# The centring ahead of a row quantisation, as a subtraction of two tensors

## The chip, the cores and the metric

The kernel runs on one core of a Trainium2 chip. The metric is the device time of one execution in microseconds, the median of several runs. A core has five engines with queues of their own: TensorE (PE; its weight loads are shown as PEld), VectorE (DVE), ScalarE (ACT), GpSimd (POOL) and SyncE (SP, which here only issues DMAs). They work at the same time and wait for each other through semaphores.

## The reference, cut to what matters

2048 tokens of 512 values go through two residual blocks. The first normalises a token, routes it by its id to one of four experts (whose matrices all come from the same tensor `ctx_2048`) and adds the expert's output. The second normalises again and runs a feed-forward layer whose activations are rounded to 8 bits and whose weights are rounded to -1, 0 and 1.

```python
x = x + _L0_xattn_ref(_layernorm(x), itok, ctx, ctx, ctx)
x = x + _L0_ffn_ref(_layernorm(x), w1, b1, ln_g, ln_b, w2, b2)
...
g = silu(h @ Wg[e].T); u = h @ Wu[e].T; y = (g * u) @ Wd[e]     # expert e of the token
...
def bitlinear158(x, w, b):
    xq = act_quant(rms_norm(x))        # round(x * 127 / max|x|) of each row, scaled back
    wq = weight_quant(w)
    return jnp.einsum('bsd,od->bso', xq, wq) + b
```

The second layer norm stands just ahead of the first `bitlinear158`. Its mean has to be taken off each row before the row's largest magnitude is known; the factors of the norm and of the rms norm go into the scale of the row.

## The kernel before, in words

The kernel has three stages. A routing stage sorts the tokens by expert into 19 units of 128 rows. Then come the units, and after them a stage that runs the feed-forward layer over 16 tiles of 128 tokens. The rows that leave a unit are scattered to a DRAM tensor `routed` and read back in the order of the tokens, so the last stage begins when the last unit has been scattered, at about 225 us.

The units are a software pipeline written out by hand. `steps` calls the function `step(i, p, ...)` of each engine for i from 0 to 20; the order of the calls in it is the order of that engine's queue, and each engine works through its queue in that order alone. In step i the first product of unit i, the second product of unit i-1 and the second LayerNorm with the quantisation of unit j = i-2 are under way, and so is the first LayerNorm of unit i+2. p is the parity that picks one of two buffers. Six middle steps run in a loop that takes two at a time, and so do four later ones; beside the units, the steps sum up the magnitudes of the feed-forward weights (`add`, on ScalarE), round them (`rnd`, on VectorE, L925), take their signs (`cut`, on ScalarE) and transpose them (`put`, on TensorE, copied out by ScalarE and by VectorE at L868 or L915).

For unit j, VectorE does this in a step, with other units' work in between: x1 is the expert's output plus the residual (L855); the statistics of x1 (bn_stats L862, bn_aggr L872) give the mean and the variance in `mv2`; L877 takes the mean off x1 and writes it to the first 512 columns of `row`; L886 takes the largest magnitude of the row; L891 makes the gated product g of unit i out of two results of ScalarE and TensorE; L901 makes the scale `amr`, for which GpSimd's `rq` is needed; L790 (in `h_full`) writes the normalised rows of unit i+2 and needs GpSimd's `rstd1`; L906 and L910 make the multiplier `qmul`; L918 takes the low half of g (`g_low` in what follows), from which TensorE transposes.

GpSimd does this in the same step: L454 adds a bias to x1 and writes it to the last columns of `row`; L455 copies the indices of the scatter; L458 and L461 make `rq` out of the variance; L430, L432 and L434 make `rstd1` and its product with the mean for unit i+2 (`rstd_one`); L467 waits for `amr`; L470 waits for `qmul` and for the centred row and quantises it in place; L475 waits for `h_full` and for ScalarE's high half (L537), and makes the low half of h; L478 scatters the row by an indirect DMA whose descriptors GpSimd makes. L443, ahead of the units, gathers the rows of x in the same manner.

L877 waits for the mean (`ln2_mv`) and, so that the buffer is free, for the scatter of two units earlier. It counts up `xc_ok`, for which L886, the next x1, the next but one mean and GpSimd's L470 wait.

Of the kernel before, what the change touches and what calls it, by code (L numbers as in the profile page):

```python
# [21 lines left out]
ALU = mybir.AluOpType  # L22
# [3 lines left out]
P = 128  # L26
TOKENS = 4 * 512
D = 512
# [22 lines left out]
def build(nc, x, itok, ctx, w1, b1, ln_g, ln_b, w2, b2, out):  # L51
# [8 lines left out]
    with stack:  # L60
        def sb(name, shape, dt):
            return stack.enter_context(nc.sbuf_tensor(name, shape, dt))

        def sem(name):
            return stack.enter_context(nc.semaphore(name))
# [35 lines left out]
        x1 = sb("x1", [P, D], F32)  # L101
        row = sb("row", [P, 2, ROW], F32)
# [57 lines left out]
        mv2 = sb("mv2", [P, 2, 2], F32)  # L160
# [91 lines left out]
        xc_ok, am_ok, amr_ok, amrec_ok, qmul_ok = (sem(n) for n in ("xc_ok", "am_ok", "amr_ok", "amrec_ok", "qmul_ok"))  # L252
# [44 lines left out]
        def has(j, n=S):  # L297

            return not isinstance(j, int) or 0 <= j < n

        def after(eng, s, v):

            if not isinstance(v, int) or v > 0:
                eng.wait_ge(s, v)
# [360 lines left out]
        def _(dve):  # L665
# [178 lines left out]
            def step(i, p, add=None, mean=False, rnd=None, cut=None, put=None):  # L844
# [28 lines left out]
                if has(j):  # L873

                    dve.wait_ge(ln2_mv, j + 1)
                    after(dve, scattered[p], 8 * (j - p))
                    nc.vector.tensor_scalar(row[:, p, 0:D], x1[:, :], mv2[:, p, 0:1], None, ALU.subtract).then_inc(xc_ok, 1)  # L877
                if isinstance(rnd, int) and rnd == 0:

                    dve.wait_ge(wsum, 1)  # L880
# [38 lines left out]
                if rnd is not None:  # L919
# [3 lines left out]
                    for w in range(2):  # L923
                        piece = raw_piece(w, rnd)
                        nc.vector.tensor_scalar(piece, piece, winv[:, w:w + 1], MAGIC, ALU.mult, ALU.add).then_inc(rounded, 1)  # L925

            steps(dve, step)


# [344 lines left out]
```

## Time and profile before

| | |
|---|---|
| runs shown | 424.08, 421.35, 423.47 us; median 423.47 us |
| profiled execution | span 421.5 us from the first to the last instruction; its time beside the span is not shown |
| busy | PE 315.1 us (75%), DVE 330.0 (78%), ACT 292.2 (69%), POOL 247.6 (59%) |
| L877 | 19 instructions, 25.3 us in all |
| mean granted TensorE clock | 0.919 of full speed |
| the stretch of the units, 84 to 200 us | POOL busy 102 of 116 us, DVE 106, PE clock 1.00 |

A row of the timeline gives the start and the duration in microseconds, the engine, the line, the operation, what it writes and reads with shapes, and in brackets the idle time of the engine just before it with what ended it. The duration of an instruction includes what it waits for inside itself, once its semaphores have let it start. In the chain of waits, "issue" is time in which an engine waited for nothing that the profile shows.

### The profile page before, as it was taken

The numbers are of one execution on the slowest core, as the hardware profiler recorded it, in microseconds if no ns is written. First come the engines' busy times: TensorE is split into PE (matmuls) and PEld (weight loads), VectorE is DVE, ScalarE is ACT, GpSimd is POOL, SyncE is SP. The second block draws the span as 40 slices with busy tenths as digits, with TensorE's granted clock in tenths as the row PEclk, the third lists the DMA queues.
The fourth block names the chain that finished last, engine by engine and source line by source line (L and its number), as shares of the span: only waits on it lengthen the run. The fifth ranks groups of instructions, "written<-read, shape, count | busy, mean of one in ns | idle before, by whom it ended". The sixth has DMA issues, their size and how long they took to land.

```text
span 421.5 us, 7120 instructions
## 1 busy us (share of the span) xinstructions
PE 315.1 (75%) x1951; PEld 155.0 (37%) x1952; DVE 330.0 (78%) x537; ACT 292.2 (69%) x323; POOL 247.6 (59%) x331
## 2 busy tenths in 40 slices
PE   0163696698788888888563938999999999995746
PEld 0162243254334344444331412434444444433232
DVE  5589167398998999889961255999999999998961
ACT  3596353687777567677630497989999999999500
POOL 2388767488888988888761022535554644544440
PEclk9999699699999999999865985999999999997859
DMA  7704998020154112111113310013223140211111
GB/s 251 273 19 137 379 336 362 22 85 1 50 178 172 53 52 99 54 50 50 68 45 75 101 50 0 27 50 101 84 68 116 33 148 15 85 52 50 50 51 50
DMA packets 18841, 41.56 MB, mean 99 GB/s; under 512 B 4336, under 2 KB 4352, under 8 KB 18048
## 3 DMA queue, kind: packets, MB, share of 16 engines
q1 hardware_dynamic: 14480, 27.58, 19.4%
q0 software_dynamic: 4336, 13.67, 9.1%
q8 instruction: 13, 0.21, 0.2%
q14 instruction: 12, 0.10, 0.1%
HBM read 28.60 MB, written 14.19 MB: 102 GB/s over the span
## 4 chain that ended last, share of the span: by engine, by line
issue 24%; PE 20%; POOL 16%; DVE 14%; DMA 14%; ACT 8%; DVEq 1%; POOLq 1%; SPq 1%; ACTq 0%
DMA stage<-in_L_ffn_w_dram 8%; PE ps L1172 7%; PE ps L1205 6%; POOL row L454 3%; DMA stage<-in_ctx_dram 3%; DVE stage L925 2%; DVE stage L945 2%; POOL rstd L432 2%; PE ps L1180 2%; DVE stage L976 2%; ACT L624 2%; POOL routed L478 2%; POOL nmr L434 2%; POOL x_slots L443 2%; DVE x_slots L980 2%
## 5 line engine op out<-in xcount | busy, mean ns | idle before, releaser
L1172 PE MATMUL ps<-halves,stage 128*128 128x512 f16 x256 | 65.0, 399 | 9.2 <-ACT stage L614 7.9
L1100 PE MATMUL ps<-ct,gT 128*128 x228 | 56.8, 402 | 16.5 <-ACT gT L576 16.0
L1100 PE MATMUL ps<-ct,hT 128*128 x228 | 59.2, 399 | 8.3 <-issue 5.5
L1205 PE MATMUL ps<-halves,stage 128*128 128x512 f16 x256 | 60.6, 393 | 5.1 <-DVE stage L945 5.1
L614 ACT ACTIVATE stage<-ps,x_slots 128x1024 f32<-128x1024 f32 x32 | 34.9, 1112 | 21.9 <-PE ps L1180 21.9
L494 POOL TENSOR_SCALAR x_slots<-x_slots 128x1 f32<-128x1 f32 x16 | 12.7, 791 | 50.7 <-ACT stage L630 50.5
L508 POOL TENSOR_SCALAR stage<-stage,x_slots 128x2048 f32<-128x2048 f32 x16 | 31.6, 1972 | 16.8 <-DVE x_slots L992 16.8
L1172 PEld LDWEIGHTS ps<-halves,stage 128*128 128x128 f16 x256 | 23.7, 101 | 41.5 <-issue 18.6
L971 DVE SCALAR_TENSOR_TENSOR stage<-stage,x_slots 128x2048 f32<-128x2048 f32 x16 | 38.5, 2408 | 0.6
L1100 PEld LDWEIGHTS ps<-ct,gT 128*128 128x128 f16 x228 | 23.1, 102 | 43.0 <-issue 23.8
L1205 PEld LDWEIGHTS ps<-halves,stage 128*128 128x128 f16 x256 | 25.0, 101 | 37.3 <-DVE stage L945 8.1
L976 DVE SCALAR_TENSOR_TENSOR stage<-stage,x_slots 128x2048 f32<-128x2048 f32 x16 | 37.5, 2344 | 1.4 <-POOL x_slots L496 1.4
L980 DVE TENSOR_REDUCE x_slots<-stage 128x1 f32<-128x2048 f32 x16 | 36.4, 2278 | 0.0
L1100 PEld LDWEIGHTS ps<-ct,hT 128*128 128x128 f16 x228 | 22.4, 102 | 33.1 <-issue 14.1
L637 ACT ACTIVATE stage<-stage 128x2048 bf16<-128x2048 f32 x16 | 30.6, 1911 | 5.1 <-DVE stage L976 5.1
L443 POOL DMA_INDIRECT x_slots<-in_x_dram,gidx x20 | 24.2, 1209 | 15.9 <-DVE gidx L744 10.3
L630 ACT ACTIVATE stage<-stage,x_slots 128x2048 bf16<-128x2048 f32 x16 | 31.9, 1994 | 0.9 <-DVE x_slots L968 0.3
L624 ACT ACTIVATE stage<-stage 128x2048 f32<-128x2048 f32 x16 | 30.5, 1904 | 0.1
L1198 PE MATMUL ps<-ident,stage 128*128 128x128 f16 x256 | 19.8, 238 | 12.9 <-POOL stage L508 11.5
L588 ACT ACTIVATE g_half<-g 128x512 f16<-128x512 f32 x19 | 12.0, 629 | 21.5 <-DVE g L891 21.4
L891 DVE SCALAR_TENSOR_TENSOR g<-ps,slot_c,silu 128x512 f32<-128x512 f32 x19 | 14.1, 744 | 16.2 <-ACT silu L580 16.2
L877 DVE TENSOR_SCALAR row<-x,mv 128x512 f32<-128x512 f32 x19 | 25.3, 1331 | 1.2
(174 smaller groups left out, 691.5 us busy)
## 6 DMA issues: line engine op xcount, KB each, us to landing
stage<-in_L_ffn_w_dram SPq DMA_DIRECT2D x2, 4096.0 KB, 30.7
x_slots<-routed SPq DMA_DIRECT2D x32, 256.0 KB, 3.0
stage<-in_ctx_dram SPq DMA_DIRECT2D x4, 1024.0 KB, 9.2
out_dram<-x_slots SPq DMA_DIRECT2D x16, 256.0 KB, 2.1
x_slots<-in_L_ffn_ln_g_dram SPq DMA_DIRECT2D x1, 1024.0 KB, 5.1
x_slots<-in_L_ffn_ln_b_dram SPq DMA_DIRECT2D x1, 1024.0 KB, 8.5
x_slots<-in_x_dram,gidx POOLq DMA_INDIRECT x20, 6.3
routed<-row,sidx_now POOLq DMA_INDIRECT x19, 3.5
```

The costliest lines, as they stand in the source:

```text
L443: nc.gpsimd.indirect_dma_start(out=x_slots[:, j * D:(j + 1) * D], out_offset=None, in_=x_rows, in_offset=bass.IndirectOffsetOnAxis(ap=gidx ...
L508: nc.gpsimd.tensor_scalar(q2[p], nrm[p], qmul2[:, p:p + 1], MAGIC + HALF_BITS, ALU.mult, ALU.add).then_inc(q2_ok, 1)
L614: nc.scalar.activation(hid[p][:, part], ps_z[:, part], ACT.Silu, scale=a1[:, bass.ds(t, 1)]).then_inc(act_ok, 1)
L624: nc.scalar.activation(hid[p], hid[p], ACT.Gelu, accum_out=hsum[:, p:p + 1]).then_inc(gelu_ok, 1)
L630: nc.scalar.activation(squares, hid[p], ACT.Square, bias=negmu[:, p:p + 1], accum_out=ssq[:, p:p + 1]).then_inc(ssq_ok, 1)
L637: nc.scalar.activation(squares, nrm[p], ACT.Square, accum_out=ssr[:, p:p + 1]).then_inc(ssr_ok, 1)
L971: nc.vector.scalar_tensor_tensor(nrm[p], hid[p], negmu[:, p:p + 1], g_bc, ALU.add, ALU.mult).then_inc(cen_ok, 1)
L976: nc.vector.scalar_tensor_tensor(nrm[p], nrm[p], rstd3[:, p:p + 1], b_bc, ALU.mult, ALU.add).then_inc(nrm_ok, 1)
L980: nc.vector.tensor_reduce(am2[:, p:p + 1], nrm[p], AX.X, ALU.max, apply_absolute_value=True).then_inc(am2_ok, 1)
L1100: last = nc.tensor.matmul(dst, lhs[:, (a * KD + k) * P:(a * KD + k + 1) * P], ct[:, bass.ds(off + (b * KD + k) * D, D)], start=(n == 0 and ...
L1172: nc.tensor.matmul(ps_z[:, c], q1T[r][:, k * P:(k + 1) * P], w1T[:, k, c], start=(k == 0), stop=False)
L1205: last = nc.tensor.matmul(ps_o[p], q2T[p][:, k * P:(k + 1) * P], w2T[:, k, :], start=(k == 0), stop=(k == KF - 1))
```

## The change

L877 was a `tensor_scalar`: one tensor, x1, and one value for each partition, the mean. It becomes a `tensor_tensor` of x1 and the mean repeated along the row by a stride of zero (`broadcast_to`). Its inputs, its output, its waits, its semaphore and its place in VectorE's queue remain.

```diff
                     dve.wait_ge(ln2_mv, j + 1)
                     after(dve, scattered[p], 8 * (j - p))
-                    nc.vector.tensor_scalar(row[:, p, 0:D], x1[:, :], mv2[:, p, 0:1], None, ALU.subtract).then_inc(xc_ok, 1)
+                    nc.vector.tensor_tensor(row[:, p, 0:D], x1[:, :], mv2[:, p, 0:1].broadcast_to([P, D]),
+                                            ALU.subtract).then_inc(xc_ok, 1)
```

## Rows read from the trace of the kernel before

**Rows 1.** The page: span, and the group of L877 (busy us, mean ns, idle before).
```profile
span 421.5 us, 7120 instructions
...
L877 DVE TENSOR_SCALAR row<-x,mv 128x512 f32<-128x512 f32 x19 | 25.3, 1331 | 1.2
```

**Rows 2.** Single lines: duration in ns (min/median/max), first and last start.
```profile
L796 DVE TENSOR_TENSOR h_half<-h,h_half x2: 693/693/693, 26.2 to 37.8; 128x512 f16<-128x512 f32 x2
...
L470 POOL TENSOR_SCALAR row<-row,qmul x19: 692/961/1542, 65.7 to 220.7; 128x512 f32<-128x512 f32 x19
...
L455 POOL COPY sidx_now<-sidx x19: 177/397/404, 62.1 to 218.4; 128x1 int32 x10, 128x1 int32<-128x1 int32 x9
```

**Rows 3.** VectorE's groups by line and form: busy us, mean ns, idle before.
```profile
L729 DVE TENSOR_TENSOR ct<-halves,pos_r 128x2048 f16<-128x2048 f32 x1 | 2.3, 2293 | 0.0
```

**Rows 4.** The chain of waits, 120 to 160 us: start, us, what.
```profile
123.83 1.27 POOL row L454
...
131.84 1.27 POOL row L454
```

**Rows 5.** The timeline of one step, 123 to 132 us.
```profile
122.70 1.09 POOL L478 DMA_INDIRECT routed<-row,sidx_now  x1 [0.18 <-issue]
...
123.11 2.28 DVE L877 TENSOR_SCALAR row<-x,mv 128x512 f32<-128x512 f32 x1
...
125.04 0.40 POOL L455 COPY sidx_now<-sidx 128x1 int32 x1
...
127.39 0.55 DVE L790 TENSOR_SCALAR h<-x_slots,mv,rstd 128x512 f32 x1 [0.49 <-POOL rstd L432]
...
128.17 0.68 DVE L918 TENSOR_TENSOR g_half<-g,g_half 128x512 f16<-128x512 f32 x1
...
128.45 0.96 POOL L470 TENSOR_SCALAR row<-row,qmul 128x512 f32<-128x512 f32 x1 [0.20 <-DVE qmul L910]
```

**Rows 6.** The timeline of the gathers beside VectorE, 18 to 50 us.
```profile
30.32 2.33 DVE L814 SCALAR_TENSOR_TENSOR halves<-stage,cinv,halves 128x2048 f16<-128x2048 f32 x1
...
33.78 2.34 DVE L814 SCALAR_TENSOR_TENSOR halves<-stage,cinv,halves 128x2048 f16<-128x2048 f32 x1
...
30.45 3.04 POOL L443 DMA_INDIRECT x_slots<-in_x_dram,gidx  x1 [0.31 <-issue]
...
33.79 0.95 POOL L443 DMA_INDIRECT x_slots<-in_x_dram,gidx  x1 [0.31 <-issue]
```

**Rows 7.** The timeline of two other steps, around 99 and 148 us.
```profile
99.29 2.06 DVE L877 TENSOR_SCALAR row<-x,mv 128x512 f32<-128x512 f32 x1
...
99.79 1.27 POOL L454 TENSOR_TENSOR row<-x,b_bc 128x512 f32<-128x512 f32 x1
...
148.82 1.62 DVE L877 TENSOR_SCALAR row<-x,mv 128x512 f32<-128x512 f32 x1
...
148.86 1.28 POOL L454 TENSOR_TENSOR row<-x,b_bc 128x512 f32<-128x512 f32 x1
```

**Rows 8.** The timeline of a step with weight rounding, 159 to 163 us.
```profile
159.19 0.49 DVE L877 TENSOR_SCALAR row<-x,mv 128x512 f32<-128x512 f32 x1
159.32 0.41 POOL L458 TENSOR_SCALAR ve<-mv 128x1 f32<-128x1 f32 x1 [0.37 <-DVE mv L872]
...
161.41 0.55 DVE L790 TENSOR_SCALAR h<-x_slots,mv,rstd 128x512 f32<-128x512 f32 x1 [0.23 <-POOL rstd L432]
```

**Rows 9.** Single rows of the timeline, at 75, 86 and 202 us.
```profile
75.56 1.06 ACT L602 ACTIVATE wq<-stage 128x1024 f16<-128x1024 f32 x1 [8.56 <-DMA stage<-in_L_ffn_w_dram]
...
86.55 0.75 DVE L891 SCALAR_TENSOR_TENSOR g<-ps,slot_c,silu 128x512 f32<-128x512 f32 x1 [0.27 <-ACT silu L580]
...
202.71 1.28 POOL L454 TENSOR_TENSOR row<-x,b_bc 128x512 f32<-128x512 f32 x1
```

**Rows 10.** The chain of waits at the last units, 190 to 226 us.
```profile
203.01 1.28 DVE row L877
...
218.58 0.50 DVE row L877
```

## The prediction

> **What bounds the kernel now.** I read the page first: the span is 421.5 us [rows 1]. The runs shown have a median of 423.47 us (421.35 to 424.08); the profiled execution's time outside its span is not shown, so I make the sum on the span and add the difference to the median.
>
> The changed line, L877, runs 19 times, once in each unit, between 62 and 219 us; nothing after 225 us is touched except by starting earlier or later. Its group takes 25.3 us, 1331 ns in the mean [rows 1], but single ones take from 0.49 to 2.28 us [rows 5, 8]: for one shape, that spread is waiting inside the instruction. The timeline of one step shows for what [rows 5]. L877 starts at 123.11 while GpSimd issues the scatter L478 (122.70 to 123.79), and it ends at 125.39, 0.29 us after GpSimd's addition L454 (123.83 to 125.10) [rows 4]. It had to let both pass. GpSimd then pays too: its one-column copy L455 takes 0.40 us and ends 0.05 after L877; where L877 isn't beside it, it takes 0.18 (its shortest is 177 ns) [rows 2, 5].
>
> The question is who sets the pace of a step. The chain of waits in that stretch goes through GpSimd's queue: L454 is its longest piece and comes round every 8.01 us [rows 4]. VectorE sits idle 0.49 us before its h_full L790 until rstd comes from L432, which stands behind L454 on GpSimd's queue; amrec, qmul and g_low L918 stand behind L790 in VectorE's queue, and GpSimd's L470 starts 0.20 us late, on qmul [rows 5]. So everything that GpSimd waits for in a step is released by GpSimd's own rstd, not by the end of L877. The 1.6 us that L877 wastes lies in front of an idle gap that remains anyway.
>
> **The change part by part.** *The instruction alone.* Removed: 19 scalar subtractions of 0.49 us undisturbed. Added: 19 subtractions of two tensors, f32, 128x512. The nearest row is L796, two f32 tensors in SBUF of this length: 693 ns; a broadcast operand costs nothing extra in L729, 2293 ns for 2048 elements with both operands broadcast, about one element per 1.07 ns [rows 2, 3]. I take 0.69: +0.20 us each. The bounds are the 0.68 of L918 and, if the broadcast took two reads an element, some 1.2 (0.69 plus 512 times 1.07 ns), which L729 speaks against.
>
> By the Trainium skill (VectorE: DVE Perf Modes, "The perf-mode tier table") an f32 tensor_scalar in SBUF runs at twice the rate of an f32 tensor_tensor; the 486 and 693 ns agree. By that rule alone, 19 times 0.2, the kernel would be 3.9 us slower.
>
> *Whom it waits for.* The new form reads two tensors from SBUF and is no longer the fast form. Two pairs of rows show how such an instruction (L814: two large SBUF tensors) stands beside GpSimd's indirect DMA L443 [rows 6]. At 30.45 the gather starts 0.13 us after L814, is held until L814's end (32.65) and lasts 3.04. At 33.79 it starts together with L814 (0.01 behind) and needs 0.95, while L814 needs its usual 2.34: neither holds the other. So the indirect DMA needs what L814 holds only at its very start. The new L877 starts 0.41 us or more after L478's start, so I let both run undisturbed. Against GpSimd's additions it does contend: L470 beside L918 (two SBUF tensors, ends 128.85) ends 0.56 us after it, where it takes 0.69 alone [rows 2, 5]; so a held GpSimd instruction has 0.13 us of its start behind it when released, and by the same reckoning L877 (0.49 alone, 0.29 after release) has 0.20.
>
> *Steps where L877 starts 0.41 to 0.47 after L478* (91.12, 107.09, 123.11, 131.13, 139.13; one shown): the new form would end at 123.11 + 0.69 = 123.80, before L454 starts at 123.83. L455 goes back to 0.18 or 0.19, so GpSimd gains 0.21 each: 5 x 0.21 = 1.05 us off. The 1.6 us that VectorE gains goes into its wait for rstd.
> *Two steps with 0.62 instead* (99.29, 115.30) [rows 7]: it ends at 99.98, L454 starts at 99.79 and needs its operands 0.13 later, at 99.92; it loses 0.06 and L455 gains 0.21: 2 x 0.15 = 0.30 off.
> *The step at 148.82* [rows 7]: both start within 0.04 us. If L454 goes first, L877 ends 0.49 after 150.14, at 150.63, and L455 waits for that, 0.2 later than now; if L877 does, L454 loses 0.43 to 0.55 (L877's end, 149.51, less 148.99) and L455 gives back 0.21: about +0.3. I take +0.25.
> *Steps where L877 starts after L454* (159.19, 168.28, 177.00, 186.07, 195.04) [rows 8]: L458 (or L461 behind it) is held to 0.05 us after L877's end, 159.73 against 159.68. That moves by 0.20, on the queue that sets the pace: 5 x 0.20 = +1.0. On VectorE the 0.20 fits into the 0.23 idle before L790.
> *The last units.* At 203.01 and 218.58 L877 itself stands in the chain [rows 10]. At 203.01 L454 is running until 203.99 [rows 9], so the new form ends 0.49 later, at 204.48 against 204.28; at 218.58 it is undisturbed: +0.2 each, +0.4.
> *Costed at nothing:* 62.26 and 68.39, ahead of ScalarE's wait for the weights until 75.56 (8.56 us); 85.05, as the next VectorE step waits 0.27 us for silu [rows 9]; and 210.62, ahead of a long TensorE stretch. If those covers were gone, 0.2 each, 0.8 together.
>
> The sum: -1.05 - 0.30 + 0.25 + 1.0 + 0.4 = **+0.3 us**: span 421.8, median 423.8.
>
> **The rivals.** *A, held as before:* L478 keeps VectorE out until L454 has gone, as now. Then the seven early steps lose 0.2 each instead of gaining (the new form ends 0.49 after release, not 0.29): 1.4 + 0.25 + 1.0 + 0.4 = +3.05, 426.5 us. For it: today's L877 is held like that; against it: the 33.79 pair.
> *B, the scatter is held (the slower side):* if L478 needs what L877 reads with at some time after the first 0.41 us, it is held to the end of L877 (123.80) and then runs the 0.84 us that the 30.45 gather ran after its release (33.49 less 32.65), to 124.64 instead of 123.79: +0.85 less the 0.21 of L455, in 7 steps +4.5, and L454 behind it no longer collides; with the other 1.65, +6.1: 429.6. It decides at the point where L478 does its last read. For it: the 30.45 gather; against it: the one at 33.79.
> By the Trainium skill (SBUF, State Buffer, "Who interferes with whom") a VectorE instruction with two SBUF inputs and a GpSimd one that reads SBUF exclude each other for the whole instruction, whichever starts first; taken word for word that gives A. The 33.79 pair does not agree with it for an indirect DMA.
> *C, VectorE sets the pace:* if the end of L877 set the step, the seven early steps would gain 1.6 each, 11.2, less 1.65: 9.6 off, 413.9. Against it: the 0.49 us idle before L790 in those steps.
> *D, the longer instruction is covered everywhere* and only L455's gain counts: 8 steps x 0.2 = -1.6, 421.9. *E, the new form runs as the old one:* 423.5.
>
> **How the numbers follow.** About 1% (4.2 us) is what a measurement tells from no change. Forecast 0.58, A 0.15, B 0.10, C 0.06, D 0.08, E 0.03. Within 1%: forecast, A, D and E, 0.84; slower by over 1%: B, 0.10; faster: C, 0.06. The range reaches from D less the runs' half spread (421.9 - 1.4 = 420.5) to A plus it (426.5 + 1.4 = 427.9) and leaves out B and C, 0.16.
>
> **What would show it.** L877's row: all near 0.69 but two or three, the longest under 1.5, and no 2.2. L455: 0.18 in the early steps, and the early step (8.01 us from L454 to L454 [rows 4]) 7.8 us long. L458 at 0.6 in the steps from 159 to 195. VectorE's busy time falls by some 12 us (19 x 0.64, from a mean of 1331 ns [rows 1] to 0.69 us) with no gain in the span: its idle time before L790 grows. L478 at 1.09 as now: over 1.5 would be B. A step that falls to 7 us or less would be C.

## The result, and the profile after

The changed kernel is slower: a median of 425.33 us (16 runs, 424.39 to 432.49) against 422.68 us of the kernel before (16 runs, 418.79 to 425.28), a ratio of 1.0083 with a 95% interval of 1.0055 to 1.0111, which is +3.5 us (2.3 to 4.7). One run of the changed kernel, the 432.49, is over 1.5% above the fastest, counts as slow and is not in the ratio, which is formed from the fast runs and is not the quotient of the two medians (these differ by 2.65 us). The predicted range holds the result; its likeliest case, +0.3 us, lies outside the measured interval. Rival A, L877 held as before, had +3.05.

In the profiled execution the span grew from 421.5 to 423.4 us. Its own time was 425.34 us, so some 2 us lie outside the span. The page of the kernel after, its span and VectorE's new group (busy us, mean ns, idle before), answer to [rows 1]:

```profile
span 423.4 us, 7120 instructions
...
L877 DVE TENSOR_TENSOR row<-x,mv 128x512 f32<-128x512 f32 x19 | 29.9, 1575 | 1.1
```

L877 did not get shorter, it got longer: 29.9 us in all where it was 25.3. Single lines of the kernel after (ns, min/median/max), which answer to [rows 2]:

```profile
L877 DVE TENSOR_TENSOR row<-x,mv x19: 691/1546/2566, 61.5 to 221.2; 128x512 f32<-128x512 f32 x19
...
L455 POOL COPY sidx_now<-sidx x19: 177/662/721, 61.4 to 221.1; 128x1 int32 x10, 128x1 int32<-128x1 int32 x9
```

The shortest, 691 ns, is the 0.69 that was predicted for the instruction alone. The rest is waiting. The timeline of one step of the kernel after (start, us), the step of [rows 5]:

```profile
122.76 1.09 POOL L478 DMA_INDIRECT routed<-row,sidx_now  x1 [0.17 <-issue]
...
123.18 2.54 DVE L877 TENSOR_TENSOR row<-x,mv 128x512 f32<-128x512 f32 x1
...
123.89 1.27 POOL L454 TENSOR_TENSOR row<-x,b_bc 128x512 f32<-128x512 f32 x1
125.10 0.66 POOL L455 COPY sidx_now<-sidx 128x1 int32 x1
...
127.71 0.55 DVE L790 TENSOR_SCALAR h<-x_slots,mv,rstd 128x512 f32 x1 [0.49 <-POOL rstd L432]
...
131.04 1.08 POOL L478 DMA_INDIRECT routed<-row,sidx_now  x1 [0.17 <-issue]
```

L877 starts 0.42 us after the scatter and 0.71 before L454, and still ends 0.56 us after L454 (125.72 against 125.16). L455 ends 0.04 after that. VectorE idles 0.49 before L790 as it did, waiting for GpSimd's rstd, so the pace is still GpSimd's; the step from scatter to scatter is 8.28 us, where it was 8.02 in the same place. In the steps with weight rounding (timeline of the kernel after, answering to [rows 8]) L458 waits for L877, which is undisturbed there:

```profile
178.95 0.69 DVE L877 TENSOR_TENSOR row<-x,mv 128x512 f32<-128x512 f32 x1
179.07 0.61 POOL L458 TENSOR_SCALAR ve<-mv 128x1 f32<-128x1 f32 x1 [0.36 <-DVE mv L872]
```

To say where the time went, I cut each profiled execution at the starts of the scatters: the 3rd, the 8th, the 10th, the 16th and the 19th and last. The five steps between the 3rd and the 8th have no rounding, the six between the 10th and the 16th have it. All numbers are us of one profiled execution of each kernel; the kernels are those of the experiments below.

| | to the 3rd | 5 early steps | 2 steps | 6 rounding steps | last 3 | behind the last scatter |
|---|---|---|---|---|---|---|
| before | 90.65 | 40.07 | 17.01 | 53.86 | 20.81 | 199.1 |
| after | 89.68 | 41.36 | 17.56 | 55.57 | 21.07 | 198.2 |
| after, again | 91.07 | 41.37 | 17.55 | 55.58 | 21.57 | 199.2 |
| extra wait, tensors | 91.57 | 40.14 | 16.97 | 55.65 | 23.07 | 200.9 |
| extra wait, scalar | 92.47 | 39.76 | 17.02 | 53.16 | 22.81 | 201.0 |
| memset, tensors | 90.48 | 35.21 | 15.82 | 54.21 | 20.59 | 199.1 |
| moved, scalar | 89.90 | 38.84 | 17.64 | 58.74 | 19.97 | 198.1 |
| tensors without rounding | 90.46 | 41.35 | 17.29 | 53.75 | 20.07 | 201.4 |
| tensors with rounding | 91.94 | 40.04 | 16.71 | 55.66 | 20.77 | 198.3 |
| moved early, scalar | 90.59 | 38.82 | 17.61 | 53.91 | 20.34 | 198.1 |
| swapped, tensors | 90.98 | 40.00 | 16.95 | 56.07 | 20.95 | 203.6 |
| moved early, tensors | 90.03 | 38.89 | 18.68 | 55.45 | 21.24 | 198.9 |

Between the 3rd and the last scatter, where 16 of the 19 L877 are, the kernel after needs 135.56 us and the kernel before 131.75: **+3.8 us**, of which 1.3 lie in the early steps (0.26 each), 0.55 in the next two, 1.7 in the rounding steps (0.28 each) and 0.3 in the last three. The first column holds three L877, which the prediction costed at nothing, and the last one none. Both differ between two executions of the same changed kernel by about a microsecond (89.68 and 91.07, 198.2 and 199.2), so nothing of the change can be read from them; in this profiled execution they happened to give back 1.9.

### The profile page after: what moved, and what is told of

Read it like the earlier page. It is cut to its first block, busy times and chain, and to the rows that moved or that the text cites. A ratio compares the mean times of both kernels' runs of the same rounds, so it can differ in the third digit from the quotient of the medians.

```text
span 423.4 us, 7120 instructions
## 1 busy us (share of the span) xinstructions
PE 314.7 (74%) x1951; PEld 155.0 (37%) x1952; DVE 332.9 (79%) x537; ACT 292.3 (69%) x323; POOL 253.2 (60%) x331
## 4 chain that ended last, share of the span: by engine, by line
issue 23%; PE 21%; POOL 18%; DVE 14%; DMA 13%; ACT 8%; POOLq 1%; SPq 1%; DVEq 1%; ACTq 0%
DMA stage<-in_L_ffn_w_dram 8%; PE ps L1173 7%; PE ps L1206 6%; POOL row L454 4%; DMA stage<-in_ctx_dram 3%; PE ps L1101 2%; POOL rstd L432 2%; DVE stage L946 2%; DVE stage L926 2%; POOL routed L478 2%; DVE stage L977 2%; PE ps L1181 2%; ACT L624 2%; POOL nmr L434 2%; POOL x_slots L443 2%
## 5 line engine op out<-in xcount | busy, mean ns | idle before, releaser
L1206 PEld LDWEIGHTS ps<-halves,stage 128*128 128x128 f16 x256 | 25.3, 102 | 37.8 <-DVE stage L946 8.1
L877 DVE TENSOR_TENSOR row<-x,mv 128x512 f32<-128x512 f32 x19 | 29.9, 1575 | 1.1
```

The lines of the kernel that those rows point to most:

```text
L1206: last = nc.tensor.matmul(ps_o[p], q2T[p][:, k * P:(k + 1) * P], w2T[:, k, :], start=(k == 0), stop=(k == KF - 1))
```

## The experiments

Two questions were open: what holds L877 in the early steps, when it starts before L454 does, and whether the two kinds of steps each carry their part of the loss.

**The order forced: L454 waits for L877.** In the steps without rounding, those of units 8 and 9 left out:

```diff
-                    apart(pool, (x1_ok, j + 1))
+                    if rnd is None and not mean:
+                        apart(pool, (x1_ok, j + 1), (xc_ok, j + 1))
+                    else:
+                        apart(pool, (x1_ok, j + 1))
```

> The changed kernel, but in the steps without weight rounding (units 0 to 7 and the last two) GpSimd's addition L454 also waits for the end of L877; the steps of units 8 and 9, around 131 and 139 us, keep the old order and serve as a comparison inside the run. Theory 1, L454 keeps L877 out: it stands behind the scatter L478 on GpSimd and has what L877 reads with before its recorded start; then L877 takes 0.69 us in the steps at 91 to 123, 0.41 us or more after L478's start, and these steps fall from 8.27 to about 7.9 us. Theory 2, L478 itself keeps L877 out until its end: then L877 takes 1.17 us (0.68 to L478's end, 0.49 more), L454 starts 0.5 later and the step takes 8.3 us. Theory 1 gives 423.5 us (five steps by 0.35 less than 425.3), theory 2 425 to 426.

Its timeline, a step with the wait and the next one without it (the line numbers are 3 higher here: L880 is L877, L481 the scatter, L457 the addition, L458 the copy):

```profile
123.80 1.09 POOL L481 DMA_INDIRECT routed<-row,sidx_now  x1 [0.18 <-issue]
...
124.21 0.69 DVE L880 TENSOR_TENSOR row<-x,mv 128x512 f32<-128x512 f32 x1
...
125.05 1.26 POOL L457 TENSOR_TENSOR row<-x,b_bc 128x512 f32<-128x512 f32 x1 [0.16 <-issue]
126.26 0.18 POOL L458 COPY sidx_now<-sidx 128x1 int32 x1
...
131.71 1.08 POOL L481 DMA_INDIRECT routed<-row,sidx_now  x1 [0.17 <-issue]
...
132.21 2.45 DVE L880 TENSOR_TENSOR row<-x,mv 128x512 f32<-128x512 f32 x1
...
132.83 1.27 POOL L457 TENSOR_TENSOR row<-x,b_bc 128x512 f32<-128x512 f32 x1
134.04 0.66 POOL L458 COPY sidx_now<-sidx 128x1 int32<-128x1 int32 x1
```

Theory 1: 0.69 us beside the scatter, with the scatter at its 1.09, and 2.45 in the next step, where only the wait is missing. The scatter neither holds L877 nor is held by it. L454 holds it, although its recorded start comes 0.6 us after L877's. The steps with the wait take 7.91 and 8.20 us in turn, the longer ones where L877 starts 0.62 after the scatter; the five together take 40.14, as much as before the change. The kernel as a whole is slower all the same, 429.46 us (1.016, 1.0089 to 1.0231), where 423.5 was expected. In the first units and the last two L454 now waits 1.7 to 3.2 us for L877, where it used to go ahead: the last three steps are 2.0 us longer than in the kernel after. The column behind the last scatter is 2.7 longer than there and has no such wait; it goes with TensorE's granted clock (last section).

**The same wait with the scalar form.**

> The kernel before (tensor and per-partition scalar) with the same extra wait of L454 on L877 in the same steps. If L454 alone keeps L877 out (theory 1): L877 takes 0.49 us, L455 0.18 and the step 7.8 us instead of 8.01; five steps give 1 us, 422 us where before has 423. If L478 keeps the scalar form out by itself (theory 2): L877 takes 0.97 us (0.68 and 0.29), L454 starts 0.35 later, the step takes 8.15 and the time is within 1 us of before, on the slower side.

The timeline of two steps:

```profile
92.47 1.08 POOL L481 DMA_INDIRECT routed<-row,sidx_now  x1 [0.17 <-issue]
...
92.88 0.49 DVE L880 TENSOR_SCALAR row<-x,mv 128x512 f32<-128x512 f32 x1
...
100.26 1.09 POOL L481 DMA_INDIRECT routed<-row,sidx_now  x1 [0.18 <-issue]
...
100.89 0.68 DVE L880 TENSOR_SCALAR row<-x,mv 128x512 f32<-128x512 f32 x1
```

Started 0.41 after the scatter, the scalar form runs in 0.49, as theory 1 has it; started 0.63 after, it takes 0.68 and ends 0.22 after the scatter's end (0.70 in the other such step). Nothing else runs on GpSimd there, so this form can be held by the scatter's later part. The two-tensor form is not: in the run above its steps with the later start (100.12, 116.22) took 0.69 too. The kernel took 427.62 us (1.0102, 1.0039 to 1.0166) where 422 was expected. The five early steps gained 0.3 us, not 1; the last three lost 2.0 to the wait, and the first and the last column are 1.8 and 1.9 longer than before.

**L454 reads nothing.** The addition became a memset of the same columns (the residual and the bias are missing from the output).

> The changed kernel with L454 replaced by a memset of the same columns, so that GpSimd reads nothing there; the residual and the bias are left out of the output. L478 and its place ahead of L877 remain. Theory 1 (L454 keeps L877 out): L877 takes 0.69 us in every early step. Theory 2 (L478 does): 1.17 us where it starts 0.41 after L478, 0.96 where it starts 0.62 after. The steps get shorter in both, by what L454 (1.27) and L455 (0.67) give back, at least 1.3 us of 8.27.

```profile
118.65 1.09 POOL L477 DMA_INDIRECT routed<-row,sidx_now  x1 [0.17 <-issue]
...
119.06 0.69 DVE L876 TENSOR_TENSOR row<-x,mv 128x512 f32<-128x512 f32 x1
...
119.75 0.54 POOL L453 MEMSET row<- 128x512 f32 x1
120.22 0.19 POOL L454 COPY sidx_now<-sidx 128x1 int32 x1
```

L877 (L876 here) takes 0.69 in every early step, and the step falls to 7.04 us. The memset stands where L454 stood, with the same waits, and writes the same columns, but it reads nothing and holds nothing. The memset is also the shorter instruction (0.54 us for 1.27), so that the reading is what holds is likely and not shown by this run alone. The single time was 417.46 us.

**L454 not directly behind the scatter.** GpSimd's one-column copy goes ahead of the addition, and the addition waits for the copy's end:

```diff
-                    apart(pool, (x1_ok, j + 1))
                     after(pool, scattered[p], done(j, p))
-                    nc.gpsimd.tensor_tensor(row[:, p, QW:ROW], x1[:, :], b2_bc[:, :], ALU.add).then_inc(row_x, 1)
                     nc.gpsimd.tensor_copy(sidx_now[:, p:p + 1], sidx[:, bass.ds(j, 1)]).then_inc(sidx_set, 1)
+                    apart(pool, (x1_ok, j + 1), (sidx_set, j + 1))
+                    nc.gpsimd.tensor_tensor(row[:, p, QW:ROW], x1[:, :], b2_bc[:, :], ALU.add).then_inc(row_x, 1)
```

> The changed kernel with GpSimd's one-column copy L455 ahead of L454, and L454 waiting for the end of that copy. L454 then no longer stands directly behind the scatter. If L454 gets hold of what L877 reads with because it follows the scatter on GpSimd with its waits already met, L877 takes 0.69 us in the early steps (starting 0.41 after L478 it ends at 1.10) and L455 0.2; the step is shorter than 8.27 by the 0.48 of L455 and longer by a gap of 0.1 to 0.3 before L454. If it does not depend on where L454 stands, L877 takes 2.5 us again.

```profile
123.00 1.09 POOL L478 DMA_INDIRECT routed<-row,sidx_now  x1 [0.18 <-issue]
...
123.41 0.69 DVE L877 TENSOR_TENSOR row<-x,mv 128x512 f32<-128x512 f32 x1
...
124.10 0.19 POOL L453 COPY sidx_now<-sidx 128x1 int32 x1
124.44 1.26 POOL L455 TENSOR_TENSOR row<-x,b_bc 128x512 f32<-128x512 f32 x1
```

L877 is free again, with no wait on it anywhere. One copy and one wait further from the scatter, the addition no longer holds it: it did when it stood right behind the scatter with its semaphores already met. The place alone is not enough, though. The copy stands there now, its waits met as well, and holds nothing; it reads one column, the addition two tensors of 512. The step is 8.00 us instead of 8.27, the gap ahead of the addition 0.15. In the rounding steps nothing is gained (56.07 us for six). The single time, 430.55 us, was high because the column behind the last scatter was 203.6 us (last section).

**Half of the change each.** The two-tensor form only where `rnd is None`, and only where it is not:

> The two-tensor form of L877 only in the steps without weight rounding (units 0 to 8 and the last two), the scalar form in the eight steps with it. If the loss is what the two traces show, 0.26 a step while L877 is held by L454 and 0.28 a step where L458 or L461 wait for L877, then this kernel has the changed kernel's early steps (8.27 us from scatter to scatter) and the old kernel's rounding steps (8.98), and half the loss: 424.5 to 425 us where before has 423. If the loss is in one of the two groups of steps alone, it is 423 or 426.5.

> The other half: the two-tensor form only in the eight steps with weight rounding. Early steps 8.01 us as before, rounding steps 9.26 as in the changed kernel, and the other half of the loss: 424.5 to 425 us where before has 423. If the early steps carried the whole loss, 423.

424.67 us (1.0018, 0.9983 to 1.0053) and 425.08 us (1.0016, 0.9988 to 1.0045). In the table each half has its own steps long and the other steps as before: 41.35 and 53.75, 40.04 and 55.66. So in the traces both kinds of steps lose, and as much as expected. The times alone do not show it, as both intervals take in no change. The ratios add to less than the whole. The two differences, 0.0034 with some 0.0045 either way, and 0.0083 with 0.0028, could both be 0.006, but the traces have it too: from the 3rd to the last scatter the halves are 0.7 and 1.4 us longer than before, 2.1 together, the whole 3.8. Of the 1.7 that is missing, 0.6 lie in the two steps around the change from one kind to the other and 1.0 in the last three.

**The whole once more, and two reorderings.** L454 moved behind rstd (L434) in GpSimd's queue, first in all steps, then only in the steps of units 0 to 7:

```diff
+                late_x = rnd is None and not mean and cut is None and put is None
...
                 if has(i + 2, SX):
                     rstd_one(i + 2, p)
                 if has(j):
+                    if late_x:
+                        apart(pool, (x1_ok, j + 1))
+                        nc.gpsimd.tensor_tensor(row[:, p, QW:ROW], x1[:, :], b2_bc[:, :], ALU.add).then_inc(row_x, 1)
```

> The kernel before with GpSimd's addition L454 moved behind the rstd of unit i+2 (L434) in GpSimd's queue; nothing else is changed. If GpSimd's queue up to rstd sets the pace, rstd comes 1.27 us earlier after L478, and VectorE's L790, qmul and the rounding with it; L877 no longer meets L454. Theory 1: L877 takes 0.49 us in the early steps; theory 2: 0.97. The sum of GpSimd's work is unchanged, so in the early steps the gain is the 0.2 of L455 and the 0.2 idle before L470 (7.6 us a step); in the rounding steps up to 1.27 a step goes. Expected 415 to 421 us; 423 if L454 meets L790 and L918 in its new place and loses there what it gained.

427.27 us (1.011, 1.0058 to 1.0162): slower, where 415 to 421 was expected. L877 is at 0.49 in every step and the early steps fall to 7.77 us, but a rounding step takes 9.8. The timeline of one of those shows the addition (L464 here) meeting L918 instead:

```profile
180.58 1.67 DVE L918 TENSOR_TENSOR g_half<-g,g_half 128x512 f16<-128x512 f32 x1
182.17 1.84 DVE L925 TENSOR_SCALAR stage<-stage,winv  x2
...
180.44 1.26 POOL L464 TENSOR_TENSOR row<-x,b_bc 128x512 f32<-128x512 f32 x1
```

L918, another subtraction of two tensors in SBUF, goes from 0.68 to 1.67 us and the rounding L925 starts a microsecond later, on the way that sets the pace in those steps (L925 has the largest share of any instruction, 15%, in the kernel before's chain of waits between 158 and 196 us).

> The kernel before with L454 moved behind rstd only in the steps of units 0 to 7, where the earlier run with the move everywhere had 7.77 us a step instead of 8.01; the other steps keep the order of before. Expected: L877 at 0.49 in the early steps, 7.77 us a step, rounding steps 8.98, in all 1.5 us less than before, 421.5 us where before has 423. If the time is lost again at the step that adds up the weights (unit 8), where the moved kernel's GpSimd waited 1.1 us, no gain.

422.85 us (0.9983, 0.9953 to 1.0013): no loss, and no gain that can be told from none, though the trace has 7.76 us for the early steps and the last scatter at 221.27 instead of 222.40. Some of the 1.25 us won in the five early steps goes back at the step behind them, 9.18 us instead of 8.00; why is read from the next kernel but one, which has the same wait there.

> The changed kernel once more, beside the old one and the next kernel on one chip. The two halves alone gave 1.0018 and 1.0016, which add to less than the 1.0083 measured for the whole. If the two halves add and nothing else comes in, 1.0035 to 1.005 and 425 to 425.5 us where before has 423.5; if the first figure holds, 1.008 and 427. The steps are 8.27 and 9.27 us as in the first trace in either case; what differs would lie in the stage behind the units, whose length was 198.2 to 203.6 us in the traces so far, with the granted TensorE clock of its first 60 us.

427.01 us (1.0089, 1.0056 to 1.0122) beside 422.74. The first figure holds. From the 3rd to the 16th scatter the parts of the table agree with the first trace within 0.02 us.

> The changed kernel with L454 moved behind rstd in the steps of units 0 to 7, where L454 keeps L877 out. L877 at 0.69 there and the early steps at 7.77 us as with the scalar form, since L877's end is not on GpSimd's way any more; rounding steps at 9.27 as in the changed kernel. Against the changed kernel 6 steps by 0.5, 3 us less; against the old one -1.5 and +1.7 to 2: 423.5 us where before has 423.5.

426.48 us (1.0078, 1.004 to 1.0115): not what was expected. The early steps did fall to 7.78, but the step behind them and the one after it took 9.38 and 9.30, 1.7 us more than before, and the rounding steps the 1.6 that they lose in the changed kernel. From the 3rd to the last scatter that leaves 134.26, 2.5 us more than before. The 9.30 is what the changed kernel takes there too (9.29). For the 9.38 the timeline has a wait of both engines (L458 is the addition here, L884 is L877):

```profile
131.17 1.26 POOL L458 TENSOR_TENSOR row<-x,b_bc 128x512 f32<-128x512 f32 x1 [1.17 <-DMA routed<-row,sidx_now]
...
131.18 1.79 DVE L884 TENSOR_TENSOR row<-x,mv 128x512 f32<-128x512 f32 x1 [2.09 <-DMA routed<-row,sidx_now]
```

They wait for the scatter of two units earlier, which started at 121.13 and landed 10.0 us later, where the median is 3.5. SyncE had issued two loads of 1 MB at 119.75 and 120.14; that these delayed the scatter was not tried. In the kernel before, the scatter of the same unit takes 8.3 us, 122.70 to 131.0, and L877 needs the buffer at 131.13, so nobody waits. A kernel that arrives earlier at this step, as the three with the moved addition do, waits there for 1.1 to 1.2 us on GpSimd.

## Why the prediction was right or wrong, point by point

- *The instruction alone, 0.69 us:* right (691 ns at the shortest), and the broadcast costs nothing beside the 693 ns of L796. That the 486 and 693 ns agree with a rate of two to one is too much said: their ratio is 1.43.
- *GpSimd sets the pace, and VectorE's wasted time lies ahead of a gap:* right. Rival C is excluded by the 0.49 us before L790, there before and after.
- *The scatter lets L877 run, and L877 the scatter:* right; L478 stays at 1.09 (rival B), and with L454 out of the way L877 takes 0.69 beside it in three experiments.
- *"The new L877 starts 0.41 us or more after L478's start, so I let both run undisturbed", and it would end before L454 starts:* **the step that failed.** The conclusion went from the scatter to everything on GpSimd up to 123.83. L454 holds L877 from before its own recorded start: standing behind the scatter with its waits met, it kept an instruction out that started 0.71 us earlier and would have ended 0.02 before it. The row was there: today's L877 let both pass [rows 5], and the prediction put that on the scatter, the only thing running, when the queue behind it held the cause. The early steps got +0.26 each instead of -0.21: for the five early steps and the two behind them +1.84 where the sum had -1.35. That is 3.2 us of the 3.5 by which the forecast (+0.3) misses the trace (+3.8).
- *Rival A:* its outcome, but its reason ("L478 keeps VectorE out until L454 has gone") is wrong; L478 does not. Its price, 0.2 a step, was 0.26: L877 ends 0.56 after L454, not 0.49, and L455 takes 0.66. The range held the result because it reached up to this rival; for the forecast's own mechanism that is luck.
- *The steps with rounding, +1.0 and +0.25 for the one at 148.82:* right in kind, L458 at 0.61 as written; measured +1.7 for the six. The remaining 0.08 a step is not explained.
- *The last units, +0.4:* 0.3 and 0.8 in the two traces.
- *19 times 0.2, 3.9 us:* the prediction gives this plain sum beside its forecast, and it comes near the measured 3.5. In the 13 steps from the 3rd to the 16th scatter the reason shows: in both kinds GpSimd waits for L877's end, after the release by L454 in the one and without any hold in the other, so what the instruction takes longer reaches the queue that sets the pace (0.26 and 0.28 a step).
- *What would show it:* L458 at 0.6 came; L877 without a 2.2, L455 at 0.18 and VectorE 12 us less busy did not (2.54, 0.66, and 332.9 us busy after 330.0).

That L454 is ahead of its record fits a rule of the Trainium skill (GPSIMD Engine Reference, "Instruction dispatch"): consecutive GpSimd instructions are no barrier between its cores, and a core that has done its share of one starts the next. If the scatter's descriptors are the work of a few cores, the others can be reading the addition's operands while the descriptors are still being made. The memset, the wait and the swapped copy all agree with it; no run here shows the cores themselves, so the mechanism inside GpSimd is argued. What is shown is that this addition, right behind the scatter with its waits met, holds L877 before its recorded start, and that it does not when it waits or stands elsewhere.

## What to carry to other kernels

A GpSimd instruction can keep VectorE out before the profile shows it running, here one that had started 0.71 us earlier: when a VectorE instruction beside GpSimd is long, look at what stands next in GpSimd's queue with its semaphores met, not only at what is running. The runs show it for an addition of two tensors behind an indirect DMA; behind another instruction it was not tried. Replacing the fast scalar form by two tensors freed nothing beside this addition: the wait stayed, and only the work after it grew, from 0.29 to 0.56 us. And a move that clears one collision has to be followed to the next one: the addition that no longer met L877 met L918, and the steps that came earlier met a scatter that had not landed.

## What the runs showed of the hardware that was not expected

- An indirect DMA on GpSimd and a subtraction of two tensors in SBUF run side by side (1.09 and 0.69 us), with starts 0.41 and 0.62 us apart; the scalar form, started 0.63 us after the scatter, was held to 0.68 us (0.49 alone), and started 0.41 after it was not.
- The stage behind the last scatter, the same code in all kernels, took between 198.1 and 203.6 us, and the twelve traces fall into groups by TensorE's granted clock 30 to 40 and 40 to 60 us after that scatter: 198.1 to 198.3 us with 0.68 or 0.69 and then 1.00, 198.9 to 199.2 with 0.50 or 0.51 and then 1.00, 200.9 to 201.4 with 0.50 and then 0.86 or 0.87, 203.6 with 0.50 and then 0.70. Two stretches of the kernel before and of the one with the swapped copy (busy us of PE, PEld, DVE, ACT and POOL, the granted clock third from the end):

```profile
252.40:262.40 10.00, 8.03 (x19) 2.25 (x20) 6.07 (x3) 8.09 (x9) 3.59 (x6) 0.50 0.00 0
262.40:282.40 20.00, 18.23 (x113) 8.43 (x113) 18.38 (x20) 18.21 (x19) 8.70 (x8) 1.00 0.12 41
```

```profile
254.90:264.90 10.00, 7.22 (x17) 2.16 (x18) 6.88 (x3) 8.88 (x11) 4.04 (x6) 0.50 0.00 0
264.90:284.90 20.00, 19.38 (x89) 8.19 (x88) 14.36 (x19) 14.85 (x14) 7.56 (x6) 0.70 0.05 14
```

  Both fall to 0.50, half of full speed (1.2 GHz of 2.4), in the first stretch, in which TensorE runs 19 and 17 matmuls. The one is back at 1.00 in the next 20 us, with 113 matmuls, and needs 199.1 us for the stage; the other has 0.70 there, with 89, and needs 203.6. What makes the clock come back sooner or later was not tried. It is why the last column of the table must be left out of a comparison of steps.
- The scatter took 3.5 us to land in the median, and 8.3 to 10.0 us in the unit beside which two loads of 1 MB had been issued; in the three kernels with the moved addition both engines waited for it.
